# Layers over four batches instead of two, four steps deep, with scores in row groups of TensorE

## The diff under test

Both first blocks (512 tokens each) now run first, one after the other, and then all four batches go through the 16 layer steps in one loop of 19 turns: in turn h, batch step h is projected, h-1 is scored and retained, h-2 is normalised and projected out, and h-3 runs the feed-forward. The experts of block 0 lie ahead of their own attention, those of block 1 for both passes fill the loop. In the first block the masked key copies are gone: a score product takes a head's 32 rows of `Kg` and `Qg`, two heads side by side in two banks; one exponential or one row maximum covers two heads (768 elements). The maxima enter the queries by another way (split on VectorE, turned, added straight from PSUM). In the loop the four row groups of scores go to four banks, group after group for each k. The state product is made in four column groups, the gate bias is added by GpSimd and no longer by TensorE, and GpSimd makes the last addition of the rotation.

```diff
+def attention(p, extra):
+    order = []
+    for n in range(16):
+        order += [("col", p, n)]
+        if n == 1:
+            order += [("turnmax", p, 0, 1)]
+        if n < 8:
+            order += [("row", p, 8 + n)]
+            if n % 4 == 3:
+                order += [("maxima", p, 1, n // 4)]
+        if n in (5, 8):
+            order += [("turnmax", p, 1, n // 8)]
+        if n >= 3 and n % 2 == 1:
+            order += [("pv", p, (n - 3) // 2)]
+        order += extra.get(n, [])
+    return order
...
+SCORE = head(0) + opening(0, 6, 16, {1: [("weights0", 0)]})
+SCORE += attention(0, {
+    1: [("stats0", 1)], 3: [("norm0", 1)], 5: [("turn0", 1)], 7: [("logits0", 1)], 9: [("weights0", 1)], 10: [("sums", 0, 0)],
+    12: [("spread", 0, 0, 0)], 13: [("spread", 0, 0, 1)], 14: [("wo0", 0, 0), ("in1", 0)], 15: [("in2", 0)],
+})
+SCORE += [("fold",), ("in3", 0), ("pv", 0, 7)]
...
+SCORE += attention(1, {
+    10: [("sums", 1, 0)], 12: [("spread", 1, 0, 0)], 13: [("spread", 1, 0, 1)], 14: [("wo0", 1, 0), ("in1", 2)], 15: [("in2", 2)],
+})
+SCORE += [("in3", 2), ("pv", 1, 7)]
...
+            def row(piece, p, n):
+                b, g, r0 = n // 8, n % 8 // 2, 2 * (n % 2)
+                vacate(piece)
+                pe.wait_ge(split_ready, 8 * p + SPLITS_FOR_GROUP[g])
+                banks = pair_banks(piece)
+                for i in range(2):
+                    for j in range(2):
+                        rows = slice(32 * (r0 + j), 32 * (r0 + j) + 32)
+                        first = b * T + (1 - i) * P
+                        mm(banks[:, j, i * T:(i + 1) * T], Qg[rows, g, first:first + P], Kg[rows, g, half(b)], start=(i == 0), stop=False,
+                           skip_group_check=True)
+                for j in range(2):
+                    last = mm(banks[:, j, P:P + T].rearrange("p (k t) -> p k t", k=2), ident_bf, twice(W["mask_q"]), start=False, stop=True,
+                              skip_group_check=True)
+                last.then_inc(rows_ps, 1)
...
+            def col(piece, p, n):
+                b, g, r0 = n // 8, n % 8 // 2, 2 * (n % 2)
+                vacate(piece)
+                pe.wait_ge(q_shifted, 4 * p + 2 * b + g // 2 + 1)
+                banks = pair_banks(piece)
+                for i in range(2):
+                    for j in range(2):
+                        rows = slice(32 * (r0 + j), 32 * (r0 + j) + 32)
+                        first = b * T + (1 - i) * P
+                        mm(banks[:, j, i * T:(i + 1) * T], Kg[rows, g, first:first + P], Qg[rows, g, half(b)], start=(i == 0), stop=False,
+                           skip_group_check=True)
+                for j in range(2):
+                    last = mm(banks[:, j, P:P + T].rearrange("p (k t) -> p k t", k=2), ident_bf, twice(W["mask_k"]), start=False, stop=True,
+                              skip_group_check=True)
+                last.then_inc(cols_ps, 1)
...
-                        if n == 2:
-                            pe.wait_ge(v_ready.sem, v_ready.at(it, 1))
-                    dst = dst.rearrange("p (h s) -> p h s", h=cnt)
-                    width = P * (1 + t_tile)
-                    mm(dst, Qg[:, g, b * T + t_tile * P:b * T + (t_tile + 1) * P],
-                       Kr[:, h:h + cnt, b * T:b * T + width], start=True, stop=False, skip_group_check=True)
...
-                def columns(n, dst):
-                    b, h = divmod(n, H0)
-                    if h == 0:
-                        pe.wait_ge(q_shifted.sem, q_shifted.at(it, 2 * b + 2))
-                    for j in range(2):
-                        k0 = b * T + (1 - j) * P
-                        mm(dst[:, j * T:(j + 1) * T], Kr[:, h, k0:k0 + P], Qg[:, h // HG, half(b)],
-                           start=(j == 0), stop=False, skip_group_check=True)
-                    mm(dst[:, P:P + T].rearrange("p (k t) -> p k t", k=2), ident_bf,
-                       W["mask_k"][:, :].bitcast(BF16).unsqueeze(1).to_broadcast([P, 2, P]), start=False, stop=True,
-                       skip_group_check=True).then_inc(cols_ps.sem, 1)
...
-                def scores(m, r):
-                    l, b = divmod(m, NB)
-                    if r == 0:
-                        pe.wait_ge(qk_copied.sem, qk_copied.at(it, m + 1))
-                        pe.wait_ge(state_ready.sem, state_ready.at(it, m + 1))
-                    if r >= 2:
-                        pe.wait_ge(att_ready.sem, att_ready.at(it, m * NR + r - 1))
-                    dst = B_bank[b] if r % 2 == 0 else bank[7]
-                    rows = slice(32 * r, 32 * r + 32)
                     for k in range(2):
-                        last = mm(dst[:, k * T:(k + 1) * T], Kh[rows, (2 * b + k) * P:(2 * b + k + 1) * P],
-                                  Qm[rows, b, k].rearrange("p j t -> p (j t)"), start=True, stop=True)
-                    last.then_inc(att_ps.sem, 1)
...
+            def scores(m):
+                pe.wait_ge(qk_copied, m + 1)
+                pe.wait_ge(state_ready, m + 1)
+                if m + 1 < HALVES:
+                    pe.wait_ge(qk_read, m + 2)
+                    pe.wait_ge(v1_ready, m + 2)
+                    pe.wait_ge(g_ready, m + 2)
+                for k in range(2):
+                    for r in range(4):
+                        rows = slice(32 * r, 32 * r + 32)
+                        last = mm(bank[r][:, half(k)], KQ[rows, (k + 1) * P:(k + 2) * P], Qm[rows, k].rearrange("p j t -> p (j t)"), start=True, stop=True)
+                        if k:
+                            last.then_inc(att_ps, 1)
+            def retain(m):
+                for q in range(2):
+                    pe.wait_ge(att_ready, 4 * m + 2 * q + 2)
+                    for k in range(2):
+                        first = q * T + k * P
+                        for r in range(4):
+                            h = 4 * q + r
+                            mm(bank[0][32 * r:32 * r + 32, first:first + P], Vr[:, m % 2, k, h, :], Pr1[:, h // 2, k, h % 2],
                                start=(k == 0), stop=(k == 1), skip_group_check=True)
-                    mm(A_bank[b][:, q * T + P:(q + 1) * T], St[:, b, 4 * q:4 * q + 4].rearrange("p h d -> p (h d)"),
-                       Qh[:, b * P:(b + 1) * P], start=False, stop=True, skip_group_check=True).then_inc(ret_ps.sem, 1)
...
-                def turn_z(m):
-                    l, b = divmod(m, NB)
-                    pe.wait_ge(g_scaled.sem, g_scaled.at(it, m + 1))
-                    for src in (Gbi, Z):
-                        if src is Z:
-                            pe.wait_ge(z_ready.sem, z_ready.at(it, m + 1))
-                        for j, k in enumerate(tiles(b)):
-                            last = mm(A_bank[b][:, j * P:(j + 1) * P], src[:, k], W["ident"][:, :], start=(src is Gbi and j == 0), stop=(src is Z), skip_group_check=True)
-                    last.then_inc(zT_ps.sem, 1)
...
+            def turn_z(m):
+                pe.wait_ge(z_ready, m + 1)
+                transposes(bank[4], [Z[:, k] for k in range(2)]).then_inc(zT_ps, 1)
...
+            def half_layer(h):
+                A, B, C, Dm = (0 <= h - i < HALVES for i in range(4))
+                fill(h, 0)
+                if C:
+                    turn_y(h - 2)
+                if A:
+                    turn(h)
+                if B:
+                    turn_qk(h - 1)
+                    state(h - 1)
+                if Dm:
+                    turn_mid(h - 3)
+                fill(h, 1)
+                if A:
+                    project(h)
+                fill(h, 2)
+                if Dm:
+                    hidden(h - 3)
+                fill(h, 3)
+                if B:
+                    scores(h - 1)
+                if C:
+                    turn_z(h - 2)
+                if Dm:
+                    last_product(h - 3)
+                fill(h, 4)
+                if C:
+                    out_project(h - 2)
+                fill(h, 5)
+                if B:
+                    retain(h - 1)
...
-            def mask_keys(p, j):
-                kind, g = SPLITS[j]
-                if kind == "k":
-                    pool.wait_ge(split_ready.sem, split_ready.at(p, j + 1))
-                    for h in range(HG - 1 - POOL_HEADS, HG - 1):
-                        G.tensor_tensor(Kr[:, HG * g + h], Kg[:, g % 2].bitcast(F32R),
-                                        W["head_mask0"][:, h:h + 1].to_broadcast([P, TOK]), ALU.mult).then_inc(k_ready_pool.sem, 1)
...
+            def add_bias(m):
+                pool.wait_ge(z_normed, m + 1)
+                G.tensor_tensor(Z[:, :], Z[:, :], Gbi[:, m % 3], ALU.add).then_inc(z_ready, 1)
+            def add_rotated(m):
+                pool.wait_ge(qk_read, m + 1)
+                G.tensor_tensor(rot[:, m % 2, 0], rot[:, m % 2, 0], rot[:, m % 2, 1], ALU.add).then_inc(qk_rotated, 1)
...
+            def maxima(p, b, j):
+                dve.wait_ge(rows_max, 16 * p + 8 * b + 4 * j + 4)
```

(286 more changed lines are left out.)

1930 lines of the change are left out of this document (729 added, 1201 removed), and 18 rows, old and new, of tables (PLAN_LAST, PLAN_NEXT).

## What the kernel has to compute

```python
xn = layernorm(x)
x = x + attention0(xn) + experts0(xn)
xn = layernorm(x)
x = x + retention_stack(xn) + experts1(xn)

def attention0(x):              # 16 heads of 8, T = 256
    scores = q @ k.T * 8**-0.5 + alibi_causal_bias
    return softmax(scores) @ v @ Wo
def experts0(x):                # top 2 of 12: 8 FFNs 128-256-128 (silu), 4 that pass x
    return sum_e w[e] * (silu(x @ w1[e].T) @ w2[e].T) + w_zero * x
def retention_stack(X):         # 4 layers, 8 heads of 16
    for i in range(4):
        h = layer_norm(X)
        att = rotate(h @ Wq) @ rotate(h @ Wk).T * decay_causal
        Y = group_norm(att @ (h @ Wv)) * gn_s + gn_b
        Yr = silu(h @ Wg) * Y @ Wo + X
        X = gelu(layer_norm(Yr) @ W1) @ W2 + Yr
    return X
def experts1(x):                # top 2 of 8 gated FFNs and one shared, half width 192
    return sum_e w[e] * ((silu(x @ g[e].T) * (x @ u[e].T)) @ d[e].T) + shared(x)
```

## The kernel as it stood

| what | value |
|---|---|
| time, median of 3 runs | 566.11 us (564.5 to 567.22) |
| span of the profiled execution, slowest core | 565.5 us |
| spans of the eight cores | 557.0 to 565.5 us |
| TensorE matmuls busy | 478.4 us, 85% |
| VectorE busy | 308.2 us, 55% |
| ScalarE busy | 230.8 us, 41% |
| GpSimd busy | 162.3 us, 29% |
| chain that ended last | PE 62%, DVE 18%, ACT 9%, POOL 4% |

### Profiler output for the unedited kernel

How to read it: one execution, slowest core, us unless ns; L and a number is a source line. 1 busy time by engine, 2 the same in 40 slices (tenths; PEclk the granted TensorE clock), 3 DMA queues, 4 the chain that set the end, 5 groups by cost and what they waited for, 6 DMA issues and landing times.

```text
span 565.5 us, 8426 instructions; the slowest of 8 cores (557.0 to 565.5 us)
## 1 busy us (share of the span) xinstructions
PE 478.4 (85%) x3200; PEld 359.0 (63%) x3200; DVE 308.2 (55%) x872; ACT 230.8 (41%) x435; POOL 162.3 (29%) x197
## 2 busy tenths in 40 slices
PE   2699889779997888989797987978888889889895
PEld 2586656557865576777575665665665657657664
DVE  3247822556674464765545693265545547566554
ACT  2338254214424434354346424531433424443532
POOL 5109610132332131321234411013232223223231
PEclk9999999768999999898798999995968979997999
DMA  8960000000000000000000000000000000000000
GB/s 211 333 230 1 1 1 1 2 1 1 1 1 1 1 1 1 2 0 1 1 1 1 19 1 2 1 1 1 1 0 1 1 1 1 2 1 2 0 1 19
DMA packets 3735, 11.97 MB, mean 21 GB/s; under 512 B 240, under 2 KB 2544, under 8 KB 3440
## 3 DMA queue, kind: packets, MB, share of 16 engines
q1 hardware_dynamic: 3696, 11.45, 6.5%
HBM read 10.92 MB, written 0.52 MB: 20 GB/s over the span
## 4 chain that ended last, share of the span: by engine, by line
PE 62%; DVE 18%; ACT 9%; POOL 4%; issue 4%; DMA 2%; SPq 1%; DVEq 0%; POOLq 0%
PE bank L604 14%; PE bank L914 7%; PE bank L871 5%; PE bank L595 4%; PE bank L927 3%; PE bank L596 3%; PE bank L597 3%; DVE xh L1486 3%; DVE Pr L1723 3%; PE bank L965 3%; PE bank L930 2%; POOL ln_r L1359 2%; DVE st L1477 2%; DMA s_ffn<-w_ffn 2%; PE bank L724 2%
## 5 line engine op out<-in xcount | busy, mean ns | idle before, releaser
L604 PE MATMUL bank<-s_ffn,hf 128*128 128x128 f32 x544 | 77.1, 288 | 6.5 <-DVE x L1556 3.0
L604 PEld LDWEIGHTS bank<-s_ffn,hf 128*128 128x128 f32 x544 | 72.4, 201 | 15.2 <-issue 9.9
L1356 POOL TENSOR_TENSOR ln_v<-mv,s_start 128x2 f32<-128x2 f32 x36 | 7.1, 196 | 258.6 <-DVE mv L1481 258.6
L1420 POOL TENSOR_TENSOR rr<-rv,s_start 128x8 f32<-128x8 f32 x32 | 51.8, 1636 | 55.6 <-DVE rv L1734 55.6
L914 PE MATMUL bank<-Km 32*128 32x256 f32 x256 | 59.1, 422 | 4.7 <-DVE Pr L1723 1.6
L1723 DVE TENSOR_TENSOR Pr<-bank,s_attn 128x512 f32<-128x512 f32 x64 | 42.2, 681 | 35.2 <-PE bank L914 35.2
L1184 ACT ACTIVATE Km<-bank,s_attn 128x256 f32<-128x256 f32 x32 | 18.1, 564 | 81.5 <-PE bank L591 81.5
L914 PEld LDWEIGHTS bank<-Km 32*128 32x128 f32 x256 | 35.1, 195 | 15.8 <-DVE Pr L1723 4.5
L1162 ACT ACTIVATE Pr<-bank 128x384 f32<-128x384 f32 x64 | 28.6, 496 | 37.7 <-PE bank L807 37.7
L871 PE MATMUL bank<-s_attn,Km 128*128 128x256 f32 x128 | 35.5, 426 | 5.9 <-ACT Km L1184 5.9
L604 PE MATMUL bank<-s_attn,Km 128*128 128x128 f32 x192 | 31.6, 305 | 6.0 <-ACT Km L1245 6.0
(11 more groups left out here) (162 smaller groups left out, 1016.3 us busy)
## 6 DMA issues: line engine op xcount, KB each, us to landing
s_attn<-w_attn SPq DMA_DIRECT2D x1, 3402.0 KB, 22.2
s_ffn<-w_ffn SPq DMA_DIRECT2D x1, 2944.0 KB, 31.2
s_ffn<-w_ffn SPq DMA_DIRECT2D x2, 768.0 KB, 10.5
s_attn<-w_attn SPq DMA_DIRECT2D x1, 583.5 KB, 9.9
s_late<-w_late SPq DMA_DIRECT2D x1, 528.0 KB, 23.3
x_in<-x SPq DMA_DIRECT2D x2, 256.0 KB, 10.0
s_ffn<-w_ffn SPq DMA_DIRECT2D x2, 256.0 KB, 6.5
out<-X SPq DMA_DIRECT2D x2, 256.0 KB, 2.3
```

Of the source, the lines that this page charges most:

```text
L604: last = mm(dst[:, col + i * P:col + (i + 1) * P], lhs[j][:, k * P:(k + 1) * P], rhs_blocks[j], start=(j == 0), stop=(j == n - 1))
L1420: G.tensor_tensor(rr[:, b, heads], rv[:, b, heads], W["minus_half"][:, 0:H1], ALU.pow).then_inc(var_root.sem, 1)
```

## Measured

New time over old: 0.7686, so faster.

The changed kernel takes 434.95 us (434.26 to 435.89, 4 runs) against 565.31 us (564.04 to 567.22) for the kernel before in the same comparison: the ratio is 0.7686, with a 95% interval of 0.7662 to 0.7709. The forecast was 503 us, 475 to 532.

A forecast was written before the change was run, and what follows sets the result against it. The prediction took TensorE to bound the kernel: 566 us less 55 us of TensorE time, less 15 us of idle time, plus 7 us lost in the attention stages, gave 503 us, range 475 to 532.

The forecast's parts named there:

- TensorE bounds this kernel, so matmul time that goes away counts almost in full in the second blocks: Second blocks: TensorE busy 184.2 of 212.0 and 168.4 of 200.5 us, so removed matmul time counts almost in full.
- 15 us of TensorE's idle time come back, less 7 us for the attention stages: Second blocks idle 60 us; four batches fill waits and one entry and end goes: 15 us back, 7 us lost.
- The 7 us: Two attention stages lose expert pieces; scores, exponential and next scores in the same banks follow each other: 7 us lost.
- The clock, named at 0.90 and left out of the sum: Second blocks: mean granted clock of 0.90 stated beside TensorE's 60 us idle; no separate clock term in the sum.
- Four row groups take the time of one, 36 us: Layer scores: four groups in four banks take 1.1 us instead of 3.4 us, in 16 steps: 36 us saved.
- Half of a block for Z, 8 us: Turning Z without the bias halves a block of 1.06 us: 0.5 x 16 = 8 us saved.
- 11 us in the first block's scores: First block: scores and row products of 49.8 us become 28 us of pairs; half of 22 us counted, 11 us.
- Slower, because VectorE's queue sets each turn: Rival: groups overlap less, VectorE's in-order queue sets each turn, TensorE's clock falls more often: about 580 us; slower 0.06.

## Review

### Why the prediction was wrong

The direction was right, and the sum was about half of what came: 63 us forecast, 130 us measured (434.95 us against 565.31 us, outside the range of 475 to 532 us). The main cause of the outcome is that four batches are in flight instead of two. A batch needs 44 to 50 us for one layer in both kernels, because its stages wait for each other, and in that time four batches now pass a layer where two did; TensorE has work while one of them waits. With only two batches in flight in the changed kernel, and the same work on every engine, it took 575.0 us: the whole gain was gone, and a layer still took a batch 44.5 to 46.8 us.

The step that failed is the reading that TensorE bounds the kernel before, and with it the size given to the four batches: 15 us of TensorE's idle time back, 8 us net. Measured, 49 us of idle time came back. A second term, a better clock, was put at nothing.

- **"TensorE bounds this kernel, so matmul time that goes away counts almost in full in the second blocks."** For the changed kernel this came true: there, making the scores 42 us longer cost 49 us. The kernel before was paced by the chain of stages through two batches, though TensorE was busy for 87% and 84% of its second blocks. With two batches in flight a layer took a batch 47 and 44 us in the two second blocks of the kernel before, and 46.8 and 44.5 us in the changed kernel cut down to two batches, where TensorE had less to do. A third run points the same way and proves less: with the four row groups put alone into the kernel before, TensorE was busy for 443.6 in place of 478.4 us and the kernel took 581 us, not 529. That edit borrows banks and adds waits for VectorE's masks (27.8 and 15.9 us), so how much of the 35 us would come through with other banks is not shown.
- **"15 us of TensorE's idle time come back, less 7 us for the attention stages."** The term that was mis-sized. Idle time over the whole span fell from 87.1 to 37.7 us, 49 us. In the second blocks it was 60 us; in the loop it is 15 us, 9 of them in the last 33 us. The 15 us were taken from no row. The waits of the kernel before (17.1 us for the layers' normalised tile, and others of up to 6.4 us each) were nearly all between stages of one batch, the kind that a second pair of batches fills. The 7 us did not come as idle time, which fell from 27 to 22 us outside the second blocks. On the slowest core the attention stages came at a lower clock: TensorE was busy for 48.4 of the 50 us from 50 to 100 us, at a granted clock of 0.76, where the attention stages of the kernel before had 1.00. On another core the same code was granted 1.00 in that window, and that core was done 11.6 us earlier (421.5 against 433.1 us).
- **The clock, named at 0.90 and left out of the sum.** In the loop it was 0.98 where the second blocks had 0.90, and over the span 0.944 where it was 0.927. An estimate of what that gave: at a mean of 0.927 a span of 565.5 us loses 0.073 x 565.5 = 41 us of full-speed time, at 0.944 a span of 433.1 us loses 24 us, 17 us less. The busy time fell by 83 us; 41 us of it are the layer scores, 15 us the first blocks' scores (49.8 to 35.1 us) and 10 us the turns of Z (17.4 to 7.0 us), and 17 us are left. That the two figures are equal is partly chance, since the rest also holds products that the change made otherwise. With two batches in flight the loop's clock was 0.87. The Trainium skill (TensorE: Matmul & The Clock Gate, "What's actually happening") states that the clock has two levels, 1.2 and 2.4 GHz, set by how busy TensorE has been recently. The loop with 109 us of idle time had the lower clock, which agrees; the runs with low clocks and hardly any idle time, below, do not follow from the busy time in the records.
- **"Four row groups take the time of one, 36 us."** Right. A step's sixteen score records took 1.15 us in the changed kernel, and the 256 records were busy for 18.3 in place of 59.1 us, 41 us less. With the overlap taken away, by letting all scores read the same 32 rows, a step's records took 3.72 us and the kernel 483.9 us, 49 us more. The same page of the Trainium skill ("Packing small matmuls — row/col tiling") says that products on different 32-row groups run together, and gives 3.07 times for four. The trace agrees: 3.72 / 1.15 = 3.2 times.
- **"Half of a block for Z, 8 us."** About right: the turns of Z were busy for 10.4 us less, and with the bias back on TensorE the kernel took 441.1 us, 6 us more.
- **"11 us in the first block's scores."** About right in busy time, 15 us. What it hid is how much the pairs' overlap matters in the new layout: with both heads of a pair on one row group the kernel took 475.3 us, 40 us more, 27 of them busy time of the scores themselves and most of the rest other products at a lower clock.
- **"Slower, because VectorE's queue sets each turn."** This did not happen. VectorE is busy for 173.7 of the loop's 228 us, 76%, and hands TensorE its tiles in time: TensorE's waits for it in the loop sum to 3 us.

The terms are not to be added across runs: 49, 40 and 6 us are each measured in the new order. That four batches in flight are needed is shown; how much of the gain they would bring with the old scores, in a kernel otherwise like the one before, was not tried.

### What to carry to other kernels

Before you count a cut on the busiest engine, ask what paces its stage; a share of 85% busy does not answer that. Take the time from one step of a batch to the same step of its next layer: if it stays the same when work is taken away, the chain through the batch sets it, and more independent batches are worth more than less work. Cut the work and deepen the interleaving together, and look at idle time and the clock together, since here the loop with more waiting also had the lower clock. Put products that contract over 32 rows side by side in different row groups and different banks: sixteen records took 1.15 us in four groups and 3.72 us in one.

### What the runs showed of the hardware

- Row groups overlap in either order of issue. Group after group (all of one group's records, then the next group's), eight records over two groups took 1.14 us; alternating between the groups, sixteen over four took 1.15 us; four on one group took 1.13 us.
- A low clock without idle time. With the loop's scores one row group at a time, TensorE was busy for all of 50 us by the records and was granted 0.94, then 0.92, against 1.00 with four groups at once. With the first block's pairs on one row group it was busy for 49.89 of the 50 us from 150 to 200 us and was granted 0.74, against 0.97 in that window with the pairs' overlap. Why the clock was lower there was not measured.
- The same code can be granted different clocks on different cores of one execution: 1.00 on core 1 and 0.76 on core 7 from 50 to 100 us of the changed kernel.
